# Layer 2's value and gate blocks leave PSUM in one copy; gate on 1024 columns; loops written out; steps in another order

## The chip, the cores and the metric

The kernel runs on one core of one Trainium2 chip. The metric is the device time of one execution in microseconds (us). The engines of a core work side by side, each through its own list of instructions, and wait for one another by semaphores: TensorE (PE: matmuls and transposes; PEld are its weight loads), VectorE (DVE), ScalarE (ACT), GpSimd (POOL) and SyncE (SP), which here issues all DMAs. Matmul results land in PSUM, in banks of 512 fp32 columns by 128 partitions; everything else lies in SBUF.

## The reference

Input x is (2, 2048, 256) fp32: 4096 tokens of 256 features. Four blocks follow one another, each added to x: `x = x + f(layernorm(x))`.

- Layer 1 attention: 16 heads of 16. A sigmoid gate per head and token is cumulated over the tokens, K is weighted with it, and Q is applied to the running sum of K times V.
- Layer 1 ffn: `gelu(x @ w1 + b1) @ w2 + b2`, 256 to 1024 to 256.
- Layer 2 attention (gated linear attention, 4 heads, keys of 32, values of 64):

```
q, k, v = x @ Wq, x @ Wk, x @ Wv;  gk = log_sigmoid(x @ gk_w1 @ gk_w2 + b) / 16
S = exp(gk_t) * S + k_t v_t^T;  o_t = q_t S          (token after token)
g = x @ Wg
o = o * rsqrt(mean(o*o) + eps) * g_norm_w * (g * sigmoid(g));  out = o @ Wo
```

- Layer 2 experts: a router picks 2 of 8 experts for each token; here all 8 are computed for all tokens and weighted, with a ninth, shared one: `silu(x @ wg) * (x @ wu) @ wd`, width 128.

## The kernel before

**Tiling.** The tokens are cut into NU = 8 units of UT = 512 (4 tiles of 128; 4 units for each of the 2 sequences, taken in turn, so unit u has parity p = u % 2). A matrix product in fp32 is made of three passes in the faster fp32r type, high times high, high times low, low times high: helper `mm3`, lines 265, 266 and 267. Every operand that comes out of a computation is therefore split: ACT writes the high part, DVE or POOL the remainder.

**Stages.** Layer 1 runs for all units first, then layer 2. Within a layer, attention of unit u+1 runs beside the ffn (or experts) of unit u; one such pair is a round. The finished x of a round is stored by one DMA (line 1384; it shows as `between<-x` in layer 1, `out<-x` in layer 2). Seven rounds make up a layer: six in a hardware loop of 3 passes with 2 rounds each (`rounds`, line 1286, `Fori` on line 1288), the seventh written out. Between the layers stands the "turn": layer 2 attention of unit 0 beside the ffn of unit 7. At the end the experts of unit 7 run alone.

**Order.** Each unit's work is cut into steps, and `ORDER` (line 1229) has, for each engine and each kind of round, the list in which that engine takes them, written out by hand: `a` is attention of u+1, `b` the ffn or experts of u, `c` attention of the unit after (its layernorm and transposes, ahead of time), `o` the output products of the attention, `d` the down products of the experts, `n` and `m` the first half of the normalisation. Inside the loop, semaphore counts depend on the round and are formed in registers.

The steps that matter here, in layer 2: `b0` statistics of x for the experts (DVE) and 1/sigma (ACT lines 322 and 325); `m0` and `b1` normalise the tiles (DVE line 314), transpose them (PE line 343) and split them (ACT line 357, DVE line 370). `b2` router (PE, then 22 small DVE operations from line 1128 to 1165). `b3` is expert 0, `b4` the transposed routing weights, `b5` to `b12` experts 1 to 8. An expert takes products g and u on PE, Exp, Ln, Exp on g (ACT lines 1108, 1110, 1112), two or three products (DVE lines 1189 to 1205), the high part (ACT line 1100) and the low part `hl` (POOL line 1219), before its down product `d`. `a2` to `a5`: the decay gate "zg" (in a2) and the four blocks vg0 to vg3, one for each token tile, of 512 columns: 256 of values, 256 of gates. `a6` q and k, `a7` transposed k, `a8` to `a12` the four chunks: mask product A (PE line 782, from `qx`, which POOL spreads out on line 1018; DVE line 974 masks it), state increments, outputs; `a10` and `a12` also the norm of the output; `a13` and `a14` its transposes and the product with Wo.

**PSUM.** Each kind of work has a ring of banks, and its uses take the banks in a fixed sequence (`USES`): class `Use` has the semaphores "full" (PE to reader) and "free" (last reader to PE); `claim` is PE's wait for "free". Ring C of layer 2 attention has two banks; the sequence is zg, vg0, vg1, vg2, vg3, q, k, KT, A0, and so on. So q takes the bank that vg2 had, and k the one of vg3.

**The gate.** For block c, `l1_gate_act` (line 877) copies the values out of the bank (line 883), takes Exp of the gates out of the bank (line 884), then Ln and Exp in place in `gg` (lines 886 and 888): sigmoid = exp(-ln(1 + exp(-g))). `l1_gate_dve` (line 891) multiplies it by g, which still lies in the bank, and frees the bank (line 895). POOL multiplies by the norm weight (line 1007), and later the normalised output by the gate (line 1029).

In layer 1, `aR` is a product with the key gate (DVE line 587), `adS` the state increments, `aA..` mask products (PE line 485, DVE line 620), `oo..` output products (PE lines 504 and 509), `bh0` to `bh7` the ffn's first product with gelu (ACT lines 693 and 698, POOL line 732), `bD0` and `bD1` its second.

Of the kernel before, what the change touches and what calls it, by code (L numbers as in the profile page):

```python
# [14 lines left out]
P = 128  # L15
B, L, D = 2, 2048, 256
UT = 512
NT = UT // P
# [78 lines left out]
def build(nc, x, wm1, wm2, wg, wgk, small, scratch, out):  # L97
# [5 lines left out]
    with ctx:  # L103
# [49 lines left out]
        vtok = vgap[:, 0:2, :].rearrange("p a (b d) -> p (a b) d", d=D)  # L153
# [9 lines left out]
        sd = vgap[:, 2:4, :].rearrange("p a (b d) -> p (a b) d", d=D)  # L163
# [42 lines left out]
        gate1 = gg[:, :, :].rearrange("p a (b d) -> p (a b) d", d=D)  # L206
# [670 lines left out]
        def l1_gate_act(act, U, c):  # L877

            u = U[0]
            m = u * NT + c + 1  # L880
            use = Use("l1", u, f"vg{c}")
            use.filled(act)
            act.activation(vtok[:, c, :], use.ps[:, 0:D], ACT.Copy).then_inc(S("l1_v"), 1)
            act.activation(gate1[:, c, :], use.ps[:, D:2 * D], ACT.Exp, scale=-1.0).then_inc(S("l1_g1"), 1)
            act.wait_ge(S("l1_g1"), m)
            act.activation(gate1[:, c, :], gate1[:, c, :], ACT.Ln, bias=1.0).then_inc(S("l1_g2"), 1)
            act.wait_ge(S("l1_g2"), m)
            act.activation(gate1[:, c, :], gate1[:, c, :], ACT.Exp, scale=-1.0).then_inc(S("l1_g3"), 1)

        def l1_gate_dve(dve, U, c):  # L890

            u = U[0]
            use = Use("l1", u, f"vg{c}")
            dve.wait_ge(S("l1_g3"), u * NT + c + 1)
            dve.tensor_tensor(gate1[:, c, :], gate1[:, c, :], use.ps[:, D:2 * D], ALU.mult)\  # L895
               .then_inc(S(use.free), 1)

        def l1_dve(dve, U, s):
# [8 lines left out]
            elif s == 2:  # L907
                l1_gate_dve(dve, U, 0)
            elif s == 3:
# [22 lines left out]
                l1_gate_dve(dve, U, 1)  # L932
            elif s in (4, 5):
                l1_gate_dve(dve, U, s - 2)
# [66 lines left out]
        def l1_pool(pool, U, s):  # L1001
            u, p, q = U
            if 2 <= s <= 5:
                c = s - 2
                Use("l1", u, f"vg{c}").emptied(pool)
                g = gate1[:, c, :].rearrange("p (h v) -> p h v", v=DV)
                pool.tensor_tensor(g, g, bc(col("gnw", DV), 1, [P, H1, DV]), ALU.mult).then_inc(S("l1_gw"), 1)  # L1007
            elif 7 <= s <= 10:
# [7 lines left out]
                else:  # L1016
                    Use("l1", u, f"A{c - 2}").filled(pool)
                pool.tensor_tensor(heads(qx1[:, c % 2, :]), bc(qp[:, c * P:(c + 1) * P], 1, [P, 4, P]),
# [6 lines left out]
        def l1_gated(pool, U, i):  # L1025
            u = U[0]
            pool.wait_ge(S("l1_acc"), u * 2 + 1 + i)
            pool.wait_ge(S("l1_gw"), u * NT + 2 * i + 2)
            pool.tensor_tensor(t3[:, i, :], t3[:, i, :], gg[:, i, :], ALU.mult).then_inc(S("l1_on"), 1)
# [183 lines left out]
        def moe_pool(pool, U, s):  # L1213
            u, p, q = U
            if 5 <= s <= 13:
# [21 lines left out]
            },  # L1237
# [314 lines left out]
```

## Time and profile before

| | us |
|---|---|
| median of 3 runs | 1309.29 |
| lowest, highest | 1308.59, 1310.76 |
| the profiled execution | 1308.96 |
| its span, first to last instruction | 1306.8 |
| mean granted TensorE clock | 0.943 of full speed |

Busy, of that span: PE 1117.8 us, PEld 837.7, DVE 784.2, ACT 542.5, POOL 339.7. The profile is one execution; an engine is busy while an instruction of it runs, and what ended the idle time before an instruction is inferred from semaphore events. The 2.2 us between span and time lie outside the first and last instruction.

### The profile page before, as it was taken

What the parts mean: (1) busy time and instruction counts of PE and PEld (TensorE: products, weight loads), DVE (VectorE), ACT (ScalarE), POOL (GpSimd) and SP (SyncE); (2) the same over time, 40 slices, a digit from 0 to 9 for tenths busy, and PEclk for the clock granted to TensorE, in tenths of its full rate; (3) what the DMA queues carried; (4) which work ended last, traced back from release to release, by engine and by line L of the source; (5) the groups of instructions that cost most, each with busy time, mean ns of one, the idle gap of its engine ahead of it and who ended that gap; (6) DMA issues with size and microseconds to landing.
All of it is one profiled execution on the core that took longest, in us unless ns stands there. A gap on an engine that the chain in (4) does not pass through costs nothing.

```text
span 1306.8 us, 20389 instructions
## 1 busy us (share of the span) xinstructions
PE 1117.8 (86%) x7524; PEld 837.7 (64%) x7524; DVE 784.2 (60%) x1466; ACT 542.5 (42%) x945; POOL 339.7 (26%) x314
## 2 busy tenths in 40 slices
PE   5789898989899899776897896987978988979887
PEld 3366666666657576565676675775766766767666
DVE  5784847484747564664756655755646566556543
ACT  5252525252525252562344343343443443443433
POOL 1232323332232424230221320322212213213112
PEclk9799999998989999896999998998999999989979
DMA  4100000000000000210001001000010000000000
GB/s 145 42 18 1 33 2 34 1 33 2 34 2 33 1 34 2 97 45 33 1 1 34 1 1 34 1 15 18 1 35 1 1 33 1 1 17 1 17 1 17
DMA packets 9601, 26.71 MB, mean 20 GB/s; under 512 B 1184, under 2 KB 1568, under 8 KB 9504
## 3 DMA queue, kind: packets, MB, share of 16 engines
q1 hardware_dynamic: 9504, 25.34, 5.6%
q8 instruction: 70, 1.15, 0.4%
q14 instruction: 27, 0.22, 0.1%
HBM read 16.95 MB, written 8.39 MB: 19 GB/s over the span
## 4 chain that ended last, share of the span: by engine, by line
PE 66%; DVE 19%; ACT 7%; issue 7%; POOL 0%; DMA 0%; DVEq 0%; POOLq 0%; SPq 0%; ACTq 0%
PE psB L265 8%; PE psA L265 8%; PE psB L267 7%; PE psB L266 7%; PE psA L266 7%; PE psA L267 7%; PE psA L485 4%; PE accA L504 3%; DVE t L577 2%; PE psA L782 2%; PE psB L1075 2%; PE accA L509 2%; PE accA L820 2%; DVE st L614 2%; PE psA L343 1%
## 5 line engine op out<-in xcount | busy, mean ns | idle before, releaser
L265 PE MATMUL psB<-xh_b,mh 128*128 128x512 f32 x384 | 165.6, 431 | 14.2 <-DVE hfull L1189 8.8
L1219 POOL TENSOR_TENSOR hl<-hfull,hh 128x512 fp32r<-128x512 f32 x72 | 93.8, 1303 | 253.9 <-ACT hh L1100 253.9
L266 PE MATMUL psB<-xl_b,mh 128*128 128x512 f32 x384 | 153.1, 399 | 0.0
L267 PE MATMUL psB<-xh_b,ml 128*128 128x512 f32 x384 | 153.0, 398 | 0.0
L1100 ACT ACTIVATE hh<-hfull 128x512 fp32r<-128x512 f32 x72 | 45.5, 632 | 165.6 <-DVE hfull L1205 149.4
L641 POOL TENSOR_TENSOR qx<-qp,sm 128x512 f32<-128x512 f32 x64 | 66.2, 1040 | 176.8 <-PE psA L485 77.4
L265 PEld LDWEIGHTS psB<-xh_b,mh 128*128 128x128 f32 x384 | 73.6, 192 | 55.2 <-issue 20.6
L620 DVE TENSOR_TENSOR am<-psA,sm 128x1024 f32<-128x1024 f32 x64 | 77.5, 1221 | 46.5 <-PE psA L485 41.8
L732 POOL TENSOR_TENSOR hl<-hfull,hh 128x512 fp32r<-128x512 f32 x64 | 81.8, 1288 | 17.9 <-ACT hh L698 17.8
L267 PEld LDWEIGHTS psB<-xh_b,ml 128*128 128x128 f32 x384 | 73.6, 192 | 17.0
L266 PEld LDWEIGHTS psB<-xl_b,mh 128*128 128x128 f32 x384 | 73.7, 192 | 15.6 <-issue 3.3
L485 PE MATMUL psA<-qx,kf 64*128 64x512 f32 x256 | 76.8, 693 | 3.6 <-DVE dst L607 2.9
L265 PE MATMUL psA<-mh,hh 128*128 128x256 f32 x256 | 76.4, 298 | 0.1
L265 PE MATMUL psB<-mh,hh 128*128 128x256 f32 x256 | 73.3, 286 | 1.4 <-POOL hl L732 1.4
L727 POOL TENSOR_TENSOR x<-x,sm 128x1024 f32<-128x1024 f32 x8 | 22.4, 2806 | 193.4 <-DVE xn_b L314 193.4
L1007 POOL TENSOR_TENSOR gg<-gg,sm 128x256 f32<-128x256 f32 x32 | 20.7, 656 | 199.1 <-DVE gg L895 199.1
L267 PE MATMUL psA<-mh,hl 128*128 128x256 f32 x256 | 72.1, 282 | 0.0
L266 PE MATMUL psA<-ml,hh 128*128 128x256 f32 x256 | 72.1, 281 | 0.0
L266 PE MATMUL psB<-ml,hh 128*128 128x256 f32 x256 | 71.7, 280 | 0.0
L267 PE MATMUL psB<-mh,hl 128*128 128x256 f32 x256 | 71.7, 280 | 0.0
L557 ACT ACTIVATE oh<-accA 128x512 fp32r<-128x512 f32 x16 | 9.6, 598 | 144.9 <-PE accA L509 144.9
L1189 DVE TENSOR_TENSOR hfull<-ktok,psB 128x512 f32<-128x512 f32 x32 | 21.9, 685 | 66.5 <-ACT ktok L1112 66.5
(260 smaller groups left out, 2944.4 us busy)
## 6 DMA issues: line engine op xcount, KB each, us to landing
x<-in_x SPq DMA_DIRECT2D x8, 512.0 KB, 3.4
between<-x SPq DMA_DIRECT2D x8, 512.0 KB, 2.6
x<-between SPq DMA_DIRECT2D x8, 512.0 KB, 3.8
out<-x SPq DMA_DIRECT2D x8, 512.0 KB, 2.9
hfull<-in_wm SPq DMA_DIRECT2D x6, 256.0 KB, 3.1
x<-in_wm SPq DMA_DIRECT2D x6, 256.0 KB, 3.2
ktok<-in_wm SPq DMA_DIRECT2D x4, 256.0 KB, 2.7
qp<-in_wm SPq DMA_DIRECT2D x3, 256.0 KB, 2.6
```

The lines of the kernel that those rows point to most:

```text
L265: pe.matmul(psum, wh, xh, start=first, stop=False, skip_group_check=True)
L266: pe.matmul(psum, wh, xl, start=False, stop=False, skip_group_check=True)
L267: return pe.matmul(psum, wl, xh, start=False, stop=last, skip_group_check=True)
L485: last = pe.matmul(use.ps[:, g, :], kf[rows, hf, c * P:(c + 1) * P], qx[rows, c % 2, :], start=True, stop=True)
L504: pe.matmul(accA[32 * i:32 * i + 32, c * P:(c + 1) * P], vgap[:, c, v:v + 32], am[:, 2 * (c % 2) + h // 4, h % 4 * P:(h % 4 + 1) * P], sta ...
L509: last = pe.matmul(accA[rows, c * P:(c + 1) * P], st0[rows, p, c, hf, :], qp0[rows, hf, c * P:(c + 1) * P], start=False, stop=c == NT - 1, ...
L577: dve.tensor_tensor_scan(t1[:, hf, :], t1[:, hf, :], zeros[:, 0:1].to_broadcast([P, UT]), cum[:, p, hf:hf + 1], ALU.add, ALU.add).then_inc ...
L620: dve.tensor_tensor(am[:, 2 * (c % 2):2 * (c % 2) + 2, :].rearrange("p g (h t) -> p (g h) t", h=4), use.ps.rearrange("p g (h t) -> p (g h) ...
L641: pool.tensor_tensor(heads(qx[:, c % 2, :]), bc(qp0[:, hf, c * P:(c + 1) * P], 1, [P, 4, P]), bc(col("hm16", 4), 2, [P, 4, P]), ALU.mult). ...
L732: pool.tensor_tensor(hl[:, j, :], hfull[:, j % 2, :], hh[:, j, :], ALU.subtract)\
L1100: act.activation(hh[:, (e - 1) % 2, :], hfull[:, (e - 1) % 2, :], ACT.Copy)\
L1219: pool.tensor_tensor(hl[:, e % 2, :], hfull[:, e % 2, :], hh[:, e % 2, :], ALU.subtract)\
```

## The change

- The values and gates of a block leave PSUM in one ACT copy of 512 columns into `vgap`, which frees the bank. The gates lie there beside the values; the decayed states `sd`, which lay in the second half of `vgap`, go to `gg`.
- When all four blocks are out, ACT takes Exp, Ln and Exp on 1024 columns at once, into `sig1`, which is the storage of `qx`. POOL multiplies the gates by the norm weight and then by the sigmoid, 1024 columns each (step 5). The first `qx` of the unit waits for that.
- DVE has no part in the gate any more.
- The loop over the rounds is a Python loop: all rounds are written out, and counts are constants.
- `ORDER` has other lists for all engines and all three kinds of rounds.

```diff
--- before.py
+++ after.py
@@ -150,7 +150,7 @@
         qp = qp0[:, 0, :]
         qx = sb("qx", [P, 2, 4 * P])
         vgap = sb("vgap", [P, NT, 2 * D])
-        vtok = vgap[:, 0:2, :].rearrange("p a (b d) -> p (a b) d", d=D)
+        vtok = vgap[:, :, 0:D]
         ktok0 = sb("ktok", [P, 2, UT])
         ktok = ktok0[:, 0, :].rearrange("p (c k) -> p c k", k=P)
         am = sb("am", [P, 4, UT])
@@ -160,7 +160,7 @@
         cum = sb("cum", [P, B, 2])
         oh, ol = sb("oh", [P, KT, UT], f32r), sb("ol", [P, KT, UT], f32r)
         st1 = sb("st1", [P, B, D])
-        sd = vgap[:, 2:4, :].rearrange("p a (b d) -> p (a b) d", d=D)
+        sd = gg[:, :, :].rearrange("p a (b d) -> p (a b) d", d=D)
         mid = sb("mid", [P, B, NT + 1])
         dec = sb("dec", [P, NT])
         dmid = sb("dmid", [P, NT])
@@ -203,7 +203,8 @@
 
         cT = hl[0:2 * NE, NF - 1, :]
         qx1 = qx[:, :, :]
-        gate1 = gg[:, :, :].rearrange("p a (b d) -> p (a b) d", d=D)
+        gate1 = vgap[:, :, D:2 * D]
+        sig1 = qx[:, :, :].rearrange("p a (b d) -> p (a b) d", d=D)
         on1 = t3[:, :, :].rearrange("p a (b d) -> p (a b) d", d=D)
 
 
@@ -877,23 +878,21 @@
         def l1_gate_act(act, U, c):
 
             u = U[0]
-            m = u * NT + c + 1
             use = Use("l1", u, f"vg{c}")
             use.filled(act)
-            act.activation(vtok[:, c, :], use.ps[:, 0:D], ACT.Copy).then_inc(S("l1_v"), 1)
-            act.activation(gate1[:, c, :], use.ps[:, D:2 * D], ACT.Exp, scale=-1.0).then_inc(S("l1_g1"), 1)
-            act.wait_ge(S("l1_g1"), m)
-            act.activation(gate1[:, c, :], gate1[:, c, :], ACT.Ln, bias=1.0).then_inc(S("l1_g2"), 1)
-            act.wait_ge(S("l1_g2"), m)
-            act.activation(gate1[:, c, :], gate1[:, c, :], ACT.Exp, scale=-1.0).then_inc(S("l1_g3"), 1)
-
-        def l1_gate_dve(dve, U, c):
-
-            u = U[0]
-            use = Use("l1", u, f"vg{c}")
-            dve.wait_ge(S("l1_g3"), u * NT + c + 1)
-            dve.tensor_tensor(gate1[:, c, :], gate1[:, c, :], use.ps[:, D:2 * D], ALU.mult)\
-               .then_inc(S(use.free), 1)
+            act.activation(vgap[:, c, :], use.ps, ACT.Copy).then_inc(S(use.free), 1)
+            if c == NT - 1:
+                if u == 0:
+                    Use("l0", NU - 1, "W1").filled(act)
+                else:
+                    Use("l1", u - 1, "A3").filled(act)
+                for cc in range(NT):
+                    Use("l1", u, f"vg{cc}").emptied(act)
+                act.activation(sig1, gate1, ACT.Exp, scale=-1.0).then_inc(S("l1_g1"), 1)
+                act.wait_ge(S("l1_g1"), u + 1)
+                act.activation(sig1, sig1, ACT.Ln, bias=1.0).then_inc(S("l1_g2"), 1)
+                act.wait_ge(S("l1_g2"), u + 1)
+                act.activation(sig1, sig1, ACT.Exp, scale=-1.0).then_inc(S("l1_g3"), 1)
 
         def l1_dve(dve, U, s):
             u, p, q = U
@@ -904,8 +903,6 @@
             elif s == 1:
                 norm_dve(dve, "l1", U, (2, 3))
                 xt_dve(dve, "l1", u)
-            elif s == 2:
-                l1_gate_dve(dve, U, 0)
             elif s == 3:
                 dve.wait_ge(S("l1_la"), u + 1)
                 Use("l1", u, "zg").emptied(dve)
@@ -929,9 +926,6 @@
                 dve.wait_ge(S("l1_rel"), u + 1)
                 dve.tensor_scalar(t2[:, 0, :], t2[:, 0, :], SPREAD * GATE_NORM, -SPREAD * GATE_NORM, ALU.min,
                                   ALU.max).then_inc(S("l1_ex"), 1)
-                l1_gate_dve(dve, U, 1)
-            elif s in (4, 5):
-                l1_gate_dve(dve, U, s - 2)
             elif s == 6:
                 use = Use("l1", u, "q")
                 use.filled(dve)
@@ -1000,11 +994,14 @@
 
         def l1_pool(pool, U, s):
             u, p, q = U
-            if 2 <= s <= 5:
-                c = s - 2
-                Use("l1", u, f"vg{c}").emptied(pool)
-                g = gate1[:, c, :].rearrange("p (h v) -> p h v", v=DV)
-                pool.tensor_tensor(g, g, bc(col("gnw", DV), 1, [P, H1, DV]), ALU.mult).then_inc(S("l1_gw"), 1)
+            if s == 5:
+                pool.wait_ge(S("l1_g1"), u + 1)
+                g = gate1.rearrange("p c (h v) -> p c h v", v=DV)
+                pool.tensor_tensor(g, g, col("gnw", DV).unsqueeze(1).unsqueeze(1).to_broadcast([P, NT, H1, DV]), ALU.mult)\
+                    .then_inc(S("l1_gw"), 1)
+                pool.wait_ge(S("l1_gw"), u * 2 + 1)
+                pool.wait_ge(S("l1_g3"), u + 1)
+                pool.tensor_tensor(gate1, gate1, sig1, ALU.mult).then_inc(S("l1_gw"), 1)
             elif 7 <= s <= 10:
                 c = s - 7
                 Use("l1", u, "q").emptied(pool)
@@ -1015,6 +1012,7 @@
                         Use("l1", u - 1, f"A{c + 2}").filled(pool)
                 else:
                     Use("l1", u, f"A{c - 2}").filled(pool)
+                pool.wait_ge(S("l1_gw"), u * 2 + 2)
                 pool.tensor_tensor(heads(qx1[:, c % 2, :]), bc(qp[:, c * P:(c + 1) * P], 1, [P, 4, P]),
                                    bc(col("hm32", H1), 2, [P, 4, P]), ALU.mult).then_inc(S("l1_qx"), 1)
                 if c == 3:
@@ -1025,8 +1023,9 @@
         def l1_gated(pool, U, i):
             u = U[0]
             pool.wait_ge(S("l1_acc"), u * 2 + 1 + i)
-            pool.wait_ge(S("l1_gw"), u * NT + 2 * i + 2)
-            pool.tensor_tensor(t3[:, i, :], t3[:, i, :], gg[:, i, :], ALU.mult).then_inc(S("l1_on"), 1)
+            pool.wait_ge(S("l1_gw"), u * 2 + 2)
+            o = t3[:, i, :].rearrange("p (c d) -> p c d", d=D)
+            pool.tensor_tensor(o, o, gate1[:, 2 * i:2 * i + 2, :], ALU.mult).then_inc(S("l1_on"), 1)
 
 
 
@@ -1228,30 +1227,30 @@
 
         ORDER = {
             "l0": {
-                "pe": "aK aZ aV bxT aR aQ bh0 bh1 bh2 aKT bh3 adS bh4 aA00 aA01 bh5 oo00 aA02 oo01 aA03 bh6 oo02 "
-                      "oo03 aA10 bh7 aA11 aA12 oo10 oo11 aA13 oo12 bD0 cxT oo13 bD1 aW0 aW1",
-                "act": "aK bln aZ bxT aV aR agate akw bh0 aKT bh1 bh2 bh3 bh4 aout0 bh5 bh6 bh7 cln aout1 cxT",
-                "dve": "bln aZ bxn ascan bxT aR agate akw aQ cln adS aA00 aA01 aA02 aA03 aout0 aA10 aA11 aA12 aA13 "
-                       "cxn bD0 aout1 cxT bD1 aW0 aW1",
-                "pool": "bxT aA00 aA01 bh0 bh1 aA02 bh2 aA03 bh3 aA10 aA11 bh4 aA12 aA13 bh5 bh6 bh7",
+                "pe": "aK aZ aV bxT aR aQ bh0 bh1 bh2 aKT bh3 bh4 adS aA00 aA01 bh5 bh6 oo00 aA02 aA03 oo01 oo02 "
+                      "bh7 oo03 aA10 aA11 bD0 oo10 aA12 aA13 oo11 cxT oo12 oo13 bD1 aW0 aW1",
+                "act": "aK bln aZ aV bxT aR agate akw bh0 bh1 aKT bh2 bh3 bh4 bh5 bh6 bh7 aout0 cln aout1 cxT",
+                "dve": "bln aZ bxn ascan aR bxT agate akw aQ cln adS aA00 aA01 aA02 aA03 aout0 aA10 aA11 aA12 cxn "
+                       "aA13 bD0 aout1 cxT bD1 aW0 aW1",
+                "pool": "bxT bh0 aA00 bh1 aA01 bh2 aA02 bh3 aA03 bh4 aA10 bh5 aA11 bh6 bh7 aA12 aA13",
             },
             "l1": {
-                "pe": "b0 a2 b1 a3 a4 b2 b3 a5 a6 b4 b5 a7 a8 a9 b6 d0 a10 o0 o1 d1 b7 o2 a11 a12 b8 d2 d3 b9 b10 "
-                      "d4 o3 d5 b11 d6 a13 c0 b12 c1 b13 a14 d7 d8",
-                "act": "a2 b0 b1 b2 a3 a4 a5 a6 b3 b4 b5 a7 b6 a8 a9 a10 a11 b7 b8 c0 b9 b10 a12 b11 a13 b12 c1 "
-                       "b13 b14 b15 a14",
-                "dve": "b0 a2 m0 b1 a3 b2 a4 a5 b3 b4 a6 a7 a8 b5 a9 b6 a10 b7 c0 b8 n0 a11 b9 b10 a12 b11 a13 c1 "
+                "pe": "b0 a2 b1 a3 a4 a5 b2 b3 a6 b4 b5 a7 a8 b6 a9 d0 o0 b7 a10 d1 o1 b8 a11 d2 o2 b9 a12 o3 d3 "
+                      "b10 d4 c0 a13 b11 d5 b12 c1 d6 a14 d7 b13 d8",
+                "act": "b0 a2 b1 a3 b2 b3 b4 a4 a5 a6 b5 b6 a7 a8 b7 c0 a9 a10 a11 b8 b9 a12 b10 a13 a14 b11 b12 "
+                       "c1 b13 b14 b15",
+                "dve": "b0 m0 b1 a2 a3 a4 a5 b2 b3 b4 a6 b5 a7 a8 c0 b6 a9 b7 a10 a11 b8 b9 a12 b10 n0 a13 b11 c1 "
                        "b12 b13 a14 b14 b15",
-                "pool": "a2 b0 a3 a4 b1 a5 b2 a6 a7 b3 a8 b4 b5 a9 b6 a10 b7 a11 c0 b8 b9 b10 b11 a12 a13 b12 b13 "
-                        "c1 a14 b14 b15",
+                "pool": "a2 a3 a4 b0 b1 a5 a6 b2 c0 b3 a7 a8 b4 b5 a9 b6 b7 a10 a11 b8 b9 a12 b10 a13 b11 b12 b13 "
+                        "c1 b14 a14 b15",
             },
             "turn": {
-                "pe": "a0 bxT a1 a2 a3 bh0 bh1 bh2 a4 bh3 a5 bh4 bh5 bh6 bh7 bD0 bD1 a6 a7 a8 a9 o0 a10 o1 a11 o2 "
-                      "o3 a12 a13 c1 a14",
-                "act": "bln a0 a1 bxT a2 a3 c0 bh0 bh1 bh2 bh3 bh4 bh5 bh6 bh7 a4 a5 a6 a7 a8 a9 a10 a11 a12 a13 "
-                       "c1 a14",
-                "dve": "bln a0 bxn N0 a1 bxT c0 a2 a3 a4 n0 a5 bD0 a6 a7 a8 a9 a10 a11 a12 bD1 a13 c1 a14",
-                "pool": "c1 a0 bxT bh0 bh1 bh2 bh3 bh4 bh5 a1 bh6 a2 bh7 a3 a4 a5 a6 a7 a8 a9 a10 a11 a12 a13 a14",
+                "pe": "bxT bh0 bh1 a0 bh2 a1 bh3 bh4 bh5 a2 bh6 bh7 a3 a4 a5 bD0 bD1 a6 a7 a8 a9 o0 a10 o1 a11 o2 "
+                      "a12 o3 a13 c1 a14",
+                "act": "bln bxT a0 bh0 bh1 a1 bh2 bh3 bh4 bh5 a2 a3 bh6 bh7 a4 a5 a6 a7 a8 a9 a10 c0 a11 a12 a13 "
+                       "a14 c1",
+                "dve": "bln a0 bxn bxT N0 a1 a2 c0 a3 a4 a5 bD0 a6 a7 a8 a9 a10 n0 a11 a12 a13 c1 bD1 a14",
+                "pool": "a0 bxT bh0 bh1 bh2 bh3 a1 a2 bh4 bh5 a3 bh6 a4 bh7 a5 a6 a7 a8 c1 a9 a10 a11 a12 a13 a14",
             },
         }
 
@@ -1285,7 +1284,7 @@
 
             def rounds(a, b):
                 edge(a, "rounds", None)
-                with eng.Fori(0, (NU - 2) // 2) as i:
+                for i in range((NU - 2) // 2):
                     for r in range(2):
                         edge(a, "round", (2 * i + r, r, i))
                         run(beside(name, a, (2 * i + r + 1, 1 - r, i + r), b, (2 * i + r, r, i),
@@ -1345,7 +1344,7 @@
         def _(sp):
             def load(src, U):
                 u, p, q = U
-                sp.dma_start(x0[:, p, :, :], src[bass.ds(u, 1)].rearrange("a p j d -> p (a j) d"))\
+                sp.dma_start(x0[:, p, :, :], src[u:u + 1].rearrange("a p j d -> p (a j) d"))\
                   .then_inc(S(f"ld{p}"), 16)
 
             def piece(i):
@@ -1381,7 +1380,7 @@
                     else:
                         sp.wait_ge(S("accB_free"), at("accB_free", u * 2 + 2))
                     dst_ = scratch if kind == "ffn" else out
-                    sp.dma_start(dst_[bass.ds(u, 1)].rearrange("a p j d -> p (a j) d"), x1[:, p, :, :])\
+                    sp.dma_start(dst_[u:u + 1].rearrange("a p j d -> p (a j) d"), x1[:, p, :, :])\
                       .then_inc(S(f"sto{p}"), 16)
 
             load(x, unit(0))
```

## Rows read from the trace of the kernel before

**Rows 1.** The page's first part: busy us, share of the span, instructions.
```profile
PE 1117.8 (86%) x7524; PEld 837.7 (64%) x7524; DVE 784.2 (60%) x1466; ACT 542.5 (42%) x945; POOL 339.7 (26%) x314
```

**Rows 2.** Timeline of SP, stores of finished units: start us, us, engine, line, operation.
```profile
262.74 0.35 SPq L1384 DMA_DIRECT2D between<-x  x1
...
329.49 0.35 SPq L1384 DMA_DIRECT2D between<-x  x1
...
397.85 0.35 SPq L1384 DMA_DIRECT2D between<-x  x1
...
699.58 0.36 SPq L1384 DMA_DIRECT2D out<-x  x1
...
787.96 0.36 SPq L1384 DMA_DIRECT2D out<-x  x1
...
879.99 0.35 SPq L1384 DMA_DIRECT2D out<-x  x1
```

**Rows 3.** Waits of PE, 611 to 1149 us: in total, times, longest us.
```profile
PE psA L265 <- DVE gg L895: 24.7, 6, 4.4
PE psB L343 <- DVE xn_b L314: 22.4, 10, 3.9
PE psA L265 <- DVE xl_a L370: 7.8, 6, 1.3
PE psA L265 <- issue: 7.7, 4, 2.0
PE psB L265 <- DVE hfull L1189: 5.7, 6, 1.0
```

**Rows 4.** Timeline of PE before and behind the wait for L895.
```profile
808.00 0.39 PE L266 MATMUL psA<-gl,xh_a 128*128 128x512 f32 x1
808.23 0.39 PE L267 MATMUL psA<-gh,xl_a 128*128 128x512 f32 x1
...
814.05 0.63 PE L266 MATMUL psA<-xl_a,gh 128*128 128x512 f32 x1
814.48 0.63 PE L267 MATMUL psA<-xh_a,gl 128*128 128x512 f32 x1
```

**Rows 5.** Timeline of DVE and ACT, 868 to 912 us: last of the statistics, 1/sigma.
```profile
880.16 0.17 DVE L301 SCALAR_TENSOR_TENSOR mv_b<-df_b,mv_b 128x4 f32<-128x4 f32 x1
...
883.71 0.28 ACT L322 ACTIVATE rs_b<-mv_b,cst 128x4 f32<-128x4 f32 x1
```

**Rows 6.** Groups by line: busy us, mean ns of one; then idle before.
```profile
L727 POOL TENSOR_TENSOR x<-x,sm 128x1024 f32<-128x1024 f32 x8 | 22.4, 2806 | 193.4 <-DVE xn_b L314 193.4
...
L1108 ACT ACTIVATE ktok<-psB 128x512 f32<-128x512 f32 x32 | 19.1, 598 | 21.7 <-PE psB L267 21.7
...
L587 DVE TENSOR_TENSOR kf<-kf,psA 128x1024 f32<-128x1024 f32 x8 | 9.7, 1212 | 0.0
...
L545 ACT ACTIVATE t<-gg,cst 128x1024 f32<-128x1024 f32 x8 | 9.2, 1151 | 0.3
```

**Rows 7.** PE in layer 1: its waits, 131 to 523.6 us; a timeline row.
```profile
PE accA L504 <- DVE am L620: 15.9, 6, 2.9
PE psB L265 <- DVE xl_b L370: 4.5, 6, 0.8
...
494.29 0.65 PE L504 MATMUL accA<-am,vgap 128*32 128x128 f32 x16 [1.35 <-DVE am L620]
```

**Rows 8.** The loop's line: durations in ns, min/median/max.
```profile
L1288 PEldq COMPARE_BRANCH  x6: 76/3296/3552, 196.5 to 1145.8; - x6
```

**Rows 9.** Timeline of DVE and POOL, 262 to 332 us.
```profile
287.05 0.15 DVE L293 TENSOR_TENSOR mv_a<-st_a 128x4 f32<-128x4 f32 x1
287.12 1.26 DVE L294 TENSOR_TENSOR mv_a<-st_a 128x4 f32<-128x4 f32 x1
...
287.06 2.54 POOL L732 TENSOR_TENSOR hl<-hfull,hh 128x512 fp32r<-128x512 f32 x2
```

**Rows 10.** The page's third part: queue, packets, MB, share of 16 engines.
```profile
q8 instruction: 70, 1.15, 0.4%
```

## The prediction

> **What bounds the kernel now.** I read the page's busy shares first: TensorE (PE) works 86% of the span [rows 1]. The other four engines have slack everywhere, so the question is only what ends PE's idle time. Next I cut the run into rounds at the stores of the finished unit. A round of layer 2 (attention of unit u+1 beside the experts of unit u) takes 88.38 us, the next one 92.03; a round of layer 1 (attention of u+1 beside the ffn of u) takes 66.75 or 68.36 [rows 2]. There are six rounds of each layer in a loop of 3 x 2, plus one written out behind the loop.
>
> Then the waits of PE over the six looped rounds of layer 2 [rows 3]. Two tower over the rest: 24.7 us in 6 waits for the gate multiply L895, 22.4 us in 10 for the normalisation L314. Under them stand 7.8 (the bank that the transposed x leaves), 7.7 us of "issue" in 4 pieces, and 5.7 for the experts' sigmoid product. The reader is to see two things. First, L895's wait falls where matrix q claims its PSUM bank: layer 2's ring C has two banks and a value/gate block keeps its bank through an ACT copy, three ACT passes and a DVE multiply. Second, the price is more than the gap: behind the gap PE issues 512-column matmuls every 0.43 us (814.05 to 814.48) where it had issued one every 0.23 (808.00 to 808.23) [rows 4]. That is the granted clock at 1.2 instead of 2.4 GHz, for nine matmuls here: 9 x 0.20 = 1.8 us. So a wait of 4.4 costs some 6.2.
>
> The wait for L314 has an ACT cause. DVE has the variance ready at 880.16 + 0.17, ACT forms 1/sigma only at 883.71 [rows 5]: in ACT's order step a2 (decay gate, then the first block's sigmoid) stands before b0.
>
> **Part 1: one copy empties the bank.** Before: ACT copy and Exp out of the bank, Ln and Exp in place, then DVE. After: one 512-column copy, of the kind of L1108, 0.60 us [rows 6]. DVE loses four multiplies a unit; DVE is no bound, so I count nothing for that. ACT's 12 passes of 256 columns become 3 of 1024, about 1.15 each by L545 [rows 6], 3.5 us together, behind the last copy. Queued behind them on ACT are the high part of expert 0 and the sigmoid of expert 1; PE fills g1 some 5 us after q's bank is free, so the 0.6 + 3.5 lie beside its work.
>
> Now the new order at that place. PE: b1, vg1, vg2, vg3, router, expert 0 (g0, u0), then q. ACT: copies of vg0 and vg1, router, the three passes of expert 0, the decay factors, and only then the copy of vg2, whose bank q needs. From g0 full to that bank free: three 512-column passes of about 0.6 (1.9, hand-overs included), decay factors, one tiny and two of 512 columns, 1.4, copy 0.6: 3.9 us. PE covers u0, 6 matmuls x 0.23 = 1.4. So a wait of 2.5 us is left. Gain there: 4.4 - 2.5 = 1.9, and the slow matmuls' 1.8 if a gap of 2.5 doesn't lower the clock. Bounds: 0 to 6.2; I take 3.0, between 1.9 and 3.7.
>
> **Part 2: what the gate now does behind the bank.** Exp starts when all four blocks are copied, 0.6 after q's bank is free; sigmoid ready 3.5 later. POOL multiplies by the norm weight meanwhile, then by the sigmoid: two passes of 1024 columns, nearest row L727 with 2.81 us [rows 6], against four short ones before. The sigmoid lives in qx, so the first qx (about 1.0) comes behind both passes: 0.6 + 3.5 + 2.8 + 1.0 = 7.9 us after q is claimed. PE needs that qx at a8, after q and k (12 x 0.23 = 2.8), the routing transposes (about 1.5 with their wait), expert 1 (12 x 0.23 + 0.5 = 3.3) and the transposes of k (0.6): 8.2 us. It is a tie. Cost 0 to 3 us a round; I take 0.3. Nothing else on POOL is near its limit: it is busy 26% of the span [rows 1]. But hl of expert 0 is queued behind both qx, and PE's first down product waits for it; it is issued one expert later, so I count nothing.
>
> **Part 3: layer 2's order.** b0 moves ahead of a2 on ACT, and DVE no longer has the first gate multiply in front of the normalisation. ACT started 883.71 - 880.33 = 3.4 us late; without that the wait falls from 3.9 (the longest of [rows 3]) to 0.5, and with it the slow stretch behind it (a further 1.5 to 1.9): gain 3.4 to 5.3, I take 4.5. d6 now stands between the transposes of the next x and the output product (covers the 1.3 wait of 7.8/6), and a down product stands between most experts (covers the 0.96 of 5.7/6) [rows 3]: 0 to 2.3, I take 1.8. Other steps are exchanged whose effect I can't order by hand; for those I set -1.0 (bounds -3 to 0).
>
> Sum of a layer 2 round: 3.0 - 0.3 + 4.5 + 1.8 - 1.0 = 8.0 us, bounds 4 to 11. It holds for the six looped rounds and the one behind: 7 x 8.0 = 56 (28 to 77).
>
> **Part 4: layer 1's order.** PE waits 15.9 us in 6 for the causal mask product L620, up to 2.9 each [rows 7]. The new order has one more ffn product (6 x about 0.28 = 1.7 us) ahead of the first output product, and the state increment a product later, so DVE isn't waited for there. After a gap of 1.35 the same 16 matmuls take 0.65 us, at full clock [rows 7]. So 2.9 becomes about 1.0 and the slow stretch (I put it at 2.4 us by the same factor of two over some 4 us) goes too: +4.3. Against it, DVE now does the product with R before the low half of ffn's transposed x: L587 is 1.21 us [rows 6], and PE already waits 4.5/6 = 0.75 there [rows 7], so -1.2. Net 3.1, bounds 0 to 5; six looped rounds 18, the written-out one (its gap was 1.35 only) 1: 19 us (0 to 32).
>
> **Part 5: the loop written out.** Each loop has two jumps back and one exit. PE's branch takes 3.30 us in the median of six, 0.08 at the least [rows 8], and PE shows 7.7 us of "issue" in 4 pieces around two jumps [rows 3]. In wall time: rounds of layer 2 with a jump are 92.03 - 88.38 = 3.65 longer [rows 2]; the two together give 7.3. In layer 1 the round with the jump is 68.36 - 66.75 = 1.6 longer, two give 3.2. Sum 10.5 (7, for layer 2 alone, to 15, at the full price of layer 2 for all four). The register arithmetic goes too; it stands before waits that last longer, so nothing.
>
> The Trainium skill ("Runtime: NRT & Kernel Launch", Instruction fetch mechanics) says that a taken branch leaves the stretch of code that was fetched ahead and must wait for a fetch, while straight code is fetched ahead with the cost mostly hidden. Branch row and rule agree; what the rule adds is that the longer program should not pay.
>
> **Part 6: turn and tail.** The turn puts ffn's transposes and h0 before layer 2's; it takes away part of a wait for the same normalisation, and pays one more activation table load. I take 2 (bounds -3 to 6). In the tail, experts alone, down products now separate neighbours that waited about 1 us: 2 (0 to 3).
>
> **Sum.** 56 + 19 + 10.5 + 4 = 89.5 us. The profiled execution took 1308.96 with a span of 1306.8; the new span is 1217.3 and the time 1219.5. The median before, 1309.29, is 0.3 above the profiled one, so I say 1220. All best bounds: 77 + 32 + 15 + 9 = 133, 1176; all worst: 28 + 0 + 7 - 3 = 32, 1277.
>
> **Rivals.**
> *POOL holds DVE.* At 287.12 a DVE operation on 4 columns takes 1.26 us where its neighbour took 0.15 at 287.05, and it ends as POOL's 1.27 us pass of 287.06 (two passes in 2.54) ends [rows 9]. So some DVE operations wait for the whole POOL operation. POOL's two new passes hold 2.8 us each. If DVE's small routing chain or state updates meet them, up to 5.6 us a round arrive on DVE; with half on the path, 7 x 2.8 = 20 us: 1240, and 1260 with all. For it: the passes lie right where DVE works for the experts. Against it: most of DVE's work there reads PSUM, and the 22 small routing steps end before, by my schedule.
> The Trainium skill ("SBUF — State Buffer", Who interferes with whom) says that a VectorE instruction with two SBUF inputs and a GpSimd one that reads SBUF exclude each other for a whole instruction, whoever is first. Rows 9 agree for the SBUF-only operations.
> *The wait only moves.* q's bank waits for ACT behind expert 0, and the tie at a8 is lost by 3 us, and layer 1 gives nothing: 7 x 4 + 10.5 + 4 = 42.5 us, 1266. For it: 2.5 us of wait computed, near the 2.9 after which layer 1's matmuls were slow. Against: every term there has slack of a microsecond on DVE.
> *Slower: code fetch on the straight path.* If written-out code stalled PE as the jump does, 1.9 us a piece (7.7/4), it would turn the sign from 89.5/1.9 = 47 stalls on; with 55 of them 1324 us. Against it: all 7.7 us of such stalls of the looped rounds are 4 pieces at two jumps, none within a round [rows 3], though a round's code is fetched anew each time: 1.15 MB of instructions came in over the run [rows 10].
> *It doesn't do what it says.* If PE's q still waited for a gate result, part 1 would give nothing: 7 x 3.0 less, 1241. The copy alone raises the free semaphore, so I give that nearly nothing.
>
> **Chances.** Forecast as told 0.55; POOL holds DVE 0.22; the wait only moves 0.15; code fetch 0.04; the remaining 0.04 for small gains under 30 us, half of them within the noise. A measurement of this kernel can tell about 0.2% (2.6 us) from no change. Faster 0.94, within it 0.02, slower 0.04. Range for 8 in 10: 1190 (better bounds of layer 2 and 1 half reached) to 1266 (close to the second rival).
>
> **What would show it.** In the changed profile: PE's wait for L895 gone, and a wait of about 2.5 us for an ACT copy of vgap before q's first matmul; the L314 wait in layer 2 under 1 us; no "issue" pieces of 1.9 us on PE; rounds of layer 2 about 80 us, all alike; of layer 1 about 62.5; L504's gap near 1 us and its 16 matmuls at 0.65. Wrong would be: a POOL wait in front of a8 of several microseconds, granted clock no higher than before, DVE operations of 2.8 us, or layer 1 rounds still at 65.

## The result and the profile after

The changed kernel takes 1201.43 us in the median of 4 runs (1199.38 to 1202.17), the kernel before 1310.03 beside it: a ratio of 0.9159, 95% interval 0.9125 to 0.9193. The forecast was 1220, range 1190 to 1266. The profiled execution has a span of 1200.2 us.

The page's first part, and of its fourth the chain's shares by engine:

```profile
PE 1084.6 (90%) x7524; PEld 833.8 (69%) x7524; DVE 749.7 (62%) x1434; ACT 540.6 (45%) x874; POOL 353.9 (29%) x298
...
PE 76%; DVE 13%; ACT 6%; issue 3%; POOL 1%; DMA 0%; DVEq 0%; POOLq 0%; SPq 0%; ACTq 0%
```

PE issues the same 7524 matmuls, in 33 us less of busy time than in [rows 1]: the same work at a higher clock (0.960 granted in the mean, 0.943 before). The other 73 of the 106.6 us of span are idle time of PE that is gone. The stores of finished units, from SP's timeline:

```profile
188.50 0.33 SPq L1383 DMA_DIRECT2D between<-x  x1
...
249.99 0.33 SPq L1383 DMA_DIRECT2D between<-x  x1
...
741.52 0.34 SPq L1383 DMA_DIRECT2D out<-x  x1
...
820.52 0.34 SPq L1383 DMA_DIRECT2D out<-x  x1
...
898.08 0.34 SPq L1383 DMA_DIRECT2D out<-x  x1
```

From store to store a round of layer 2 takes 79.0 to 79.3 us (one 77.6), of layer 1 61.5 to 61.8; before 88.4 to 88.7 without a jump of the loop and 92.0 with one, and 65.4 to 68.4 ([rows 2] shows two of each). The last round of each layer is shorter in every kernel and is left out of such figures. Cut at SP's marks, the 106.6 us of span came from: seven rounds of layer 2, 624.0 to 548.2 (-75.8); seven of layer 1, 454.8 to 427.6 (-27.2); tail 72.0 to 67.9 (-4.1); prologue -1.1; and the turn 87.3 to 88.8 (+1.5). Waits of PE over the six rounds of layer 2, and over layer 1 (in us, times, longest):

```profile
PE psA L266 <- ACT vgap L883: 11.1, 6, 2.3
PE psB L1074 <- DVE hl L1199: 5.2, 6, 0.9
PE psB L344 <- DVE xn_b L315: 4.3, 12, 0.7
PE psA L344 <- DVE xn_a L315: 2.3, 6, 0.4
PE psA L266 <- DVE xl_a L371: 0.3, 1, 0.3
...
PE psB L266 <- DVE xl_b L371: 17.0, 7, 2.5
PE accA L505 <- DVE am L621: 3.8, 3, 1.6
```

Against [rows 3]: the 24.7 of the gate multiply are 11.1 for an ACT copy; the 22.4 of the normalisation 4.3; of xl_a 7.8, 0.3 are left; "issue" is gone, and so is the 5.7 behind L1189. In layer 1, over all seven rounds, 18.8 behind the mask product became 3.8, and 5.3 behind xl_b grew to 17.0 ([rows 7] has 15.9 and 4.5 in six of them).

### The profile page after: what moved, and what is told of

It is laid out like the page before. It is cut to its first block, busy times and chain, and to the rows that moved or that the text cites. A ratio compares the mean times of both kernels' runs of the same rounds, so it can differ in the third digit from the quotient of the medians.

```text
span 1200.2 us, 18978 instructions
## 1 busy us (share of the span) xinstructions
PE 1084.6 (90%) x7524; PEld 833.8 (69%) x7524; DVE 749.7 (62%) x1434; ACT 540.6 (45%) x874; POOL 353.9 (29%) x298
## 4 chain that ended last, share of the span: by engine, by line
PE 76%; DVE 13%; ACT 6%; issue 3%; POOL 1%; DMA 0%; DVEq 0%; POOLq 0%; SPq 0%; ACTq 0%
PE psB L266 11%; PE psB L268 10%; PE psB L267 10%; PE psA L266 8%; PE psA L268 7%; PE psA L267 7%; PE psA L486 5%; PE accA L505 3%; DVE t L578 2%; PE psA L783 2%; PE accA L821 2%; PE psB L1074 2%; PE accA L510 2%; PE psA L344 2%; PE psA L776 1%
## 5 line engine op out<-in xcount | busy, mean ns | idle before, releaser
L268 PE MATMUL psB<-xh_b,ml 128*128 128x512 f32 x384 | 157.9, 411 | 0.0
L267 PE MATMUL psB<-xl_b,mh 128*128 128x512 f32 x384 | 157.1, 409 | 0.0
L621 DVE TENSOR_TENSOR am<-psA,sm 128x1024 f32<-128x1024 f32 x64 | 76.7, 1218 | 63.0 <-PE psA L486 57.2
L266 PEld LDWEIGHTS psB<-xh_b,mh 128*128 128x128 f32 x384 | 76.3, 199 | 51.0 <-DVE xl_b L371 25.0
L268 PEld LDWEIGHTS psB<-xh_b,ml 128*128 128x128 f32 x384 | 76.2, 198 | 18.2
L267 PEld LDWEIGHTS psB<-xl_b,mh 128*128 128x128 f32 x384 | 76.6, 200 | 14.8
L266 PE MATMUL psA<-mh,hh 128*128 128x256 f32 x256 | 83.2, 325 | 0.0
L694 ACT ACTIVATE hfull<-psB,sm 128x512 f32<-128x512 f32 x64 | 43.7, 683 | 57.0 <-PE psB L268 35.1
L486 PE MATMUL psA<-qx,kf 64*128 64x512 f32 x256 | 65.3, 625 | 0.0
L1000 POOL TENSOR_TENSOR vgap<-vgap,sm 128x1024 f32<-128x1024 f32 x8 | 16.0, 2000 | 161.0 <-ACT qx L891 161.0
```

The lines of the kernel that those rows point to most:

```text
L266: pe.matmul(psum, wh, xh, start=first, stop=False, skip_group_check=True)
L267: pe.matmul(psum, wh, xl, start=False, stop=False, skip_group_check=True)
L268: return pe.matmul(psum, wl, xh, start=False, stop=last, skip_group_check=True)
L486: last = pe.matmul(use.ps[:, g, :], kf[rows, hf, c * P:(c + 1) * P], qx[rows, c % 2, :], start=True, stop=True)
L621: dve.tensor_tensor(am[:, 2 * (c % 2):2 * (c % 2) + 2, :].rearrange("p g (h t) -> p (g h) t", h=4), use.ps.rearrange("p g (h t) -> p (g h) ...
L694: act.activation(hfull[:, j % 2, :], use.ps, ACT.Gelu, bias=col("b1", NF)[:, j:j + 1])\
```

## Experiments

Each row gives the median, and the ratio to the kernel before with its 95% interval. The kernels ran in groups, each beside the kernel before, whose median was 1310.0 to 1310.6 in the first groups and 1308.3 in the last (order_old, act_a4_early, combined, pool_third_pass). Between groups the ratios are to be compared.

| kernel | us | ratio |
|---|---|---|
| changed | 1201.4 | 0.9159 (0.9125-0.9193) |
| unroll_only | 1297.4 | 0.9903 (0.9882-0.9925) |
| order_old | 1295.0 | 0.9903 (0.9868-0.9938) |
| loop_kept | 1225.1 | 0.9344 (0.9309-0.9380) |
| gate_old | 1321.7 | 1.0084 (1.0052-1.0116) |
| l1_old_order | 1275.2 | 0.9729 (0.9710-0.9749) |
| l0_old_order | 1224.6 | 0.9350 (0.9319-0.9381) |
| turn_old_order | 1197.8 | 0.9146 (0.9112-0.9179) |
| l0_xl_first | 1203.4 | 0.9189 (0.9159-0.9218) |
| turn_prep_later | 1197.6 | 0.9145 (0.9114-0.9177) |
| act_a4_early | 1224.5 | 0.9366 (0.9343-0.9389) |
| combined | 1222.6 | 0.9359 (0.9335-0.9383) |
| pool_third_pass | 1204.0 | 0.9211 (0.9186-0.9236) |

**unroll_only**: the kernel before, with the loops written out.

```diff
-                with eng.Fori(0, (NU - 2) // 2) as i:
+                for i in range((NU - 2) // 2):
...
```

> The kernel before with nothing changed but the loops written out. My theory: only the taken jumps go, two in each layer, 3.65 us each in layer 2 and 1.6 each in layer 1: 10.5 us less, about 1299, and no round without a jump changes (layer 2 rounds all 88.4). Rival 1: register arithmetic stood on the path, then rounds without a jump get shorter too and the whole is 1290 or less. Rival 2: straight code stalls on its fetch, then it is 1305 or more.

13.0 us less. All rounds of layer 2 take 88.6 to 88.9 us from store to store, as those without a jump did: the register arithmetic cost nothing there. In layer 1 four of the five between the first six stores stand at 65.3, one at 66.7. Rival 2 is out. The theory's sum is 2.5 short, but the parts are other ones: in the profiles layer 2 gives 6.0 us where 7.3 were expected, and layer 1 7.0 where 3.2 were, partly in rounds without a jump (66.75 became 65.26). So the first rival stays open for layer 1.

**loop_kept**: the reverse edit on the changed kernel.

> The changed kernel with the hardware loop kept (and the gate's wait naming two of the four blocks, which covers the others). My theory: 10.5 us of jumps come back, 1212; two rounds of layer 2 have two PE gaps of about 1.9 us without a releaser. Rival: the shorter rounds of the new order expose the jump fully or register waits too, 1218 or more. Rival: the jump is hidden now, 1203.

23.7 us more, not 10.5: the first rival. PE's waits in the six looped rounds of layer 2:

```profile
PE psA L266 <- ACT vgap L883: 9.9, 6, 2.3
PE psB L1074 <- DVE hl L1199: 5.2, 6, 0.9
PE psA L266 <- issue: 4.2, 2, 2.2
PE psA L268 <- issue: 3.4, 2, 2.2
```

The gaps are 7.6 us, no more than in [rows 3]. But stores stand 86.2 and 84.4 us apart in the rounds with a jump, against 77.1 to 78.7: 7 us a jump. Before the change a jump fell beside a wait for the normalisation that was there anyway, and shortened it. PE before, in a round without a jump and in one with it:

```profile
704.77 1.10 PE L343 MATMUL psB<-sm,xn_b 128*128 128x128 f32 x4 [3.90 <-DVE xn_b L314]
...
796.73 2.31 PE L343 MATMUL psB<-sm,xn_b 128*128 128x128 f32 x8 [2.96 <-DVE xn_b L314]
```

Now nothing absorbs it, and the matmuls behind run slow. That is layer 2, 12.3 us longer in the profile. The other half, 13.3 us, lies in layer 1: its two rounds with a jump are 3.2 and 4.8 us longer, the other five 0.7 to 2.1 except the first, which is 0.3 shorter. PE's waits show 4.2 us of jumps there and 3.4 more for L621; how much of the rest is register arithmetic on other engines stays open.

**gate_old and l1_old_order**: the changed kernel with the old gate, and with the old order of layer 2. **order_old**: with all three old orders, so new gate and written-out loops alone.

```diff
# gate_old, ACT, each block
-            act.activation(vgap[:, c, :], use.ps, ACT.Copy).then_inc(S(use.free), 1)
+            act.activation(vtok[:, c, :], use.ps[:, 0:D], ACT.Copy).then_inc(S("l1_v"), 1)
+            act.activation(gate1[:, c, :], use.ps[:, D:2 * D], ACT.Exp, scale=-1.0).then_inc(S("l1_g1"), 1)
...
# l1_old_order
-                "act": "b0 a2 b1 a3 b2 b3 b4 a4 a5 a6 b5 ...
+                "act": "a2 b0 b1 b2 a3 a4 a5 a6 b3 b4 b5 ...
```

> The changed kernel's orders and written-out loops, with the gate as before (three passes and a DVE multiply hold the bank). My theory: the new order of layer 2 needs the short hold of the bank, since blocks 1 to 3 follow one another on PE; PE waits for the DVE gate multiply again, more than once in a round, and rounds of layer 2 take 86 us or more: 1250 or above. Rival: the orders carry the gain by themselves, 1215 or less.

> The changed kernel with layer 2's order as before. My theory: the wait for the gate multiply is gone, but 1/sigma is late again on ACT and PE waits about 3 us for the normalisation with slow matmuls behind it: rounds of layer 2 take about 85 us instead of 79, 1243. Rival: the copy alone gives everything in layer 2, 1205 or less. Rival: ACT's three passes of 1024 columns in front of expert 0 stall PE in the old order, 1260 or more.

> The changed kernel with all three orders as before: the new gate and the written-out loops alone. Theory from the runs so far (gate and order of layer 2 only pay together): 1275.2 with layer 2's order old, plus the 23.2 of layer 1's order, minus the 3.6 of the turn's: 1295, the same as the loops written out alone (1297.4) within the noise. Rival: the parts add up singly, the gate alone is worth 20 us or more, 1277 or less.

This is where the gain sits. The new orders with the old gate are slower than the kernel before, by 0.8%. The new gate in the old orders is worth nothing that can be told: its ratio is that of the loops written out alone, 0.9903. Its waits of PE in layer 2 are 11.0 us fewer (71.9 for 82.9), but PE is busy 8.7 us longer with the same matmuls, at a granted clock of 0.93 for 0.96. With the new gate in place, layer 2's order gives 74 us (l1_old_order against the changed kernel). In gate_old PE waits for the gate multiply 59.4 us in 23, since blocks 1 to 3 follow one another and each needs a bank back, and again for the routing weights (20.6 in 8); its rounds of layer 2 take 91.6 to 93.1 us and its turn 108.8 instead of 88.8. In l1_old_order the bank wait is gone and rounds still take 88.4 to 89.1 us, 1275 in all: the rival of 1260 or more, not the 1243 of the theory. Its timeline, ACT, then DVE, then POOL, then PE:

```profile
777.58 1.06 ACT L891 ACTIVATE qx<-vgap 128x1024 f32<-128x1024 f32 x1
778.67 1.06 ACT L893 ACTIVATE qx<-qx 128x1024 f32<-128x1024 f32 x1
779.77 1.06 ACT L895 ACTIVATE qx<-qx 128x1024 f32<-128x1024 f32 x1
780.73 0.58 ACT L1107 ACTIVATE qp<-psB 128x512 f32<-128x512 f32 x1
...
778.78 1.99 DVE L1164 TENSOR_TENSOR cwr<-cw,cwr 128x32 fp32r<-128x32 f32 x1
782.73 0.69 DVE L1188 TENSOR_TENSOR hfull<-qp,psB 128x512 f32<-128x512 f32 x1 [1.97 <-ACT qp L1111]
...
778.72 2.00 POOL L1000 TENSOR_TENSOR vgap<-vgap,sm 128x1024 f32<-128x1024 f32 x1 [23.85 <-ACT qx L891]
...
780.91 0.60 PE L1059 MATMUL psB<-sm,cwr 128*16 128x128 f32 x4 [1.28 <-DVE cwr L1164]
784.88 0.76 PE L1074 MATMUL psB<-hl,selr 16*128 16x512 f32 x1 [3.37 <-DVE hl L1199]
```

The wait moved. The three long ACT passes stand before expert 0's sigmoid (L1107 at 780.73); DVE waits 1.97 for it, then PE 3.37 for the routing weights (L1074), which DVE copies behind expert 0's products. The wait for the normalisation, up to 2.7 us, is there too. And a DVE operation on 32 columns (L1164) takes 1.99 us beside POOL's pass of 2.00, and PE waits 1.28 for it.

**act_a4_early**: I tried to take away the 11.1 us left for the ACT copy. **combined** adds turn_prep_later.

```diff
-                "act": "b0 a2 b1 a3 b2 b3 b4 a4 a5 a6 b5 ...
+                "act": "b0 a2 b1 a3 b2 a4 b3 b4 a5 a6 b5 ...
```

> The changed kernel, with ACT's step a4 (decay factors, copy of the third value/gate block) ahead of expert 0's sigmoid instead of behind it, in layer 2's order. My theory: PE's q finds its bank free, the wait for the ACT copy (11.1 us in 6, up to 2.3) and the slow stretch around it go: 1.5 to 3 us in each of 7 rounds, 1185. Rival: expert 0's sigmoid is 1.8 us later and PE waits for c0 instead: 1199 to 1203.

> The changed kernel with both: ACT's a4 ahead of expert 0's sigmoid, and the first four weight pieces of the turn behind ffn's transposed x. If both work alone they add: 1185 - 4 = 1181. If only the turn's works: 1197.5.

23 us slower, nearly all of it in layer 2 (571.2 us against 548.2 in the profiles; by the ratios, which come from different groups, the kernel is 27 slower); combined is 21 slower than the changed kernel, with the same loss in layer 2 (570.5) and the turn at 85.8. The wait for the copy went, and q ran at full clock. But now everything on ACT is earlier, and POOL's gate passes come while DVE still works on the routing. DVE and POOL of act_a4_early; POOL and the last routing steps of the changed kernel; DVE and POOL in combined's first round:

```profile
844.46 0.18 DVE L1157 RECIPROCAL dn<-dn 128x4 f32<-128x4 f32 x1
844.67 1.69 DVE L1159 TENSOR_TENSOR cw<-cw,dn 128x32 f32<-128x32 f32 x1
846.40 0.18 DVE L1162 CAST cwr<-cw 128x32 fp32r<-128x32 f32 x1
846.62 2.33 DVE L1164 TENSOR_TENSOR cwr<-cw,cwr 128x32 fp32r<-128x32 f32 x1
...
844.32 2.00 POOL L1000 TENSOR_TENSOR vgap<-vgap,sm 128x1024 f32<-128x1024 f32 x1 [19.20 <-ACT qx L891]
846.56 2.34 POOL L1004 TENSOR_TENSOR vgap<-vgap,qx 128x1024 f32<-128x1024 f32 x1 [0.24 <-ACT qx L895]
```

```profile
837.76 2.00 POOL L1000 TENSOR_TENSOR vgap<-vgap,sm 128x1024 f32<-128x1024 f32 x1 [20.72 <-ACT qx L891]
...
836.57 0.19 DVE L1159 TENSOR_TENSOR cw<-cw,dn 128x32 f32<-128x32 f32 x1
836.79 0.18 DVE L1162 CAST cwr<-cw 128x32 fp32r<-128x32 f32 x1
837.01 0.19 DVE L1164 TENSOR_TENSOR cwr<-cw,cwr 128x32 fp32r<-128x32 f32 x1
```

```profile
598.61 1.99 DVE L1162 CAST cwr<-cw 128x32 fp32r<-128x32 f32 x1
...
598.56 2.00 POOL L1000 TENSOR_TENSOR vgap<-vgap,sm 128x1024 f32<-128x1024 f32 x1 [29.85 <-ACT qx L891]
```

L1159 ends at 846.36, within 0.04 of POOL's first pass; L1164 starts 0.06 behind the start of the second and ends 0.05 behind its end. That adds 1.50 + 2.14 = 3.6 us to the routing, and PE waits 4.30 for it (25.5 us in 7 over layer 2), with matmuls of 512 columns 0.43 us apart behind it. The rounds follow the holds: 81.9 to 82.2 us where both steps are held, 79.7 in the one where L1164 alone is (1.96 us), 79.0 in the changed kernel, where neither is. The CAST of act_a4_early ran between the two passes and so says nothing; the one of combined began 0.05 behind the start of a pass, took 1.99 instead of 0.18, and ended with it. A RECIPROCAL inside the first pass took 0.18 as ever, and the operations with an input in PSUM took 0.69 beside POOL's passes as elsewhere. In the changed kernel the first pass starts 0.56 after the routing has ended. This is the rule of the Trainium skill that the prediction weighed ("SBUF — State Buffer", Who interferes with whom): two SBUF inputs against a GpSimd operation that reads SBUF, whole instruction against whole instruction. These runs agree for the two routing steps of that kind, in that they are held and in the moment of release. They show more than this sentence says: a CAST with one SBUF input was held as well.

**pool_third_pass**: one more POOL pass over the gate.

```diff
+                pool.tensor_tensor(gate1, gate1, zeros[:, 0:1].unsqueeze(1).to_broadcast([P, NT, D]), ALU.add).then_inc(S("l1_gw"), 1)
```

> The changed kernel with one more pass of POOL over the gate (zero is added, 1024 columns) between the two. In the changed profile the first qx ends at 843.6 and PE takes it at 844.7, so 1.1 us are to spare. My theory: the pass takes about 2.1 us, PE waits about 1 us at a8 in each round of layer 2, 8 us in all: 1209. Rival (POOL holds DVE): 2.1 us and more come on in each round, 1218 or above. Rival (POOL off the path): 1201.

2.6 us more by the medians and 6.8 by the ratios (0.9211 against 0.9159, whose intervals overlap); in the profiles layer 2 is 4.1 us longer. The 8 of the theory were a little high, and 1218 is out. The pass takes 1.90 us, and PE waits for qx 3.6 us in 5. The routing isn't held: L1166, the same step two lines further down, takes 0.19 in all rounds. So POOL's chain is near PE, as the forecast had it, and 1.9 us more on it cost about 0.6 us a round; 3.6 us of held DVE cost 3.3.

**l0_old_order**, **turn_old_order**: one order each as before.

> The changed kernel with layer 1's order as before. In the changed kernel layer 1 rounds take 61.6 us against 65.4 to 68.4. My theory: the order is worth about 4 us in each of six rounds, nothing in the seventh, and part of the prologue: 1201 + 24 = 1225, with the wait of PE for L621 at 2.9 us and slow matmuls behind it. Rival: the written-out loop gives part of it (register waits on the path in layer 1), then 1215 or less.

> The changed kernel with the turn's order as before. The turn took 87.3 us before (store at 523.55 to load at 610.86) and takes 88.8 now. My theory: the new order of the turn loses 4.8 us where ffn's first product waits for the low half of x behind four weight pieces, and wins 3 elsewhere: 1.5 less with the old order, 1200. Rival: the old order with the new gate is worse than before since the gate's passes meet the gelu's table loads, 1205 or more.

Layer 1's order is worth 23.2 us, as expected (21.7 of it in layer 1's rounds, which take 65.3 to 66.7 again); PE's waits for L621 are 19.0 us again. The turn takes 85.9 us in its old order and 88.8 in the new; the medians differ by 3.6 us with overlapping intervals, so the times alone don't show it.

**l0_xl_first**, **turn_prep_later**: repairs of the two places that got worse.

```diff
# l0_xl_first, DVE in layer 1
-                "dve": "bln aZ bxn ascan aR bxT agate ...
+                "dve": "bln aZ bxn ascan bxT aR agate ...
# turn_prep_later
-            first["xT"] = steps.index(("ffn", unit(NU - 1), "xT"))
+            first["xT"] = steps.index(("ffn", unit(NU - 1), "xT")) + 1
```

> The changed kernel with one step moved: in layer 1 DVE makes the low half of ffn's transposed x before the product with R, as before the change. My theory: PE's wait for it falls from 2.4 to about 1.2 us, and the 18 matmuls behind it are no longer partly slow: 2 us in each of 7 rounds, 1187. Rival: the product with R is then late for the key chain, PE waits for the transposes of K instead, and nothing is won: 1199 to 1203.

> The changed kernel with the first four weight pieces of layer 2 split behind ffn's transposed x of the turn, not before it. My theory: PE's wait of 4.8 us in the turn falls to about 2, with the slow stretch behind it 3 to 4 us less: 1197.5. Rival: the pieces are then late for something else in the turn, no change: 1201.

The first fails: PE's waits over layer 1 in that run were

```profile
PE accA L505 <- DVE am L621: 11.8, 8, 1.6
PE psB L266 <- DVE xl_b L371: 9.2, 7, 1.3
PE psA L486 <- POOL qx L642: 3.2, 7, 0.5
PE psA L465 <- DVE kf L598: 3.0, 7, 0.4
```

8 us less before ffn's product, 8 more before the first output product and 6 at two new places: DVE is late as a whole here, and the order chooses where PE notices. The second works in its place (the turn falls from 88.8 to 85.0, PE's wait of 4.8 there to 1.9), and the median of 1197.6 is the lowest seen beside turn_old_order's; it can't be told from the changed kernel by the times.

## Why the prediction came out as it did

The mechanism and the sign were right, 89.5 us forecast and 108.6 measured. With unroll_only as the middle, the profiles give 69.8 us for the seven rounds of layer 2 (56 forecast), 20.2 for layer 1 (19), 11.6 for the loop (10.5), 3.0 for turn and tail (4), and 2.1 ahead of layer 1 that no part has. Most of the miss is layer 2.

- *Part 1, bank.* Right in kind; 2.5 us of wait forecast, 1.07 to 2.3 found. PE's waits at this place fell by 16.9 us over seven rounds, 2.4 each for the 1.9 computed. What it did not say is that the edit is worth nothing without the order, nor the order without it: I had priced part 1 at 3.0 us a round by itself (21 us), and order_old gives nothing over unroll_only. The rival "it doesn't do what it says" took the same 21 us for the loss if q still waited for a gate result, 1241; gate_old, where it does, takes 1321.7, since vg2 and vg3 wait too and the turn with them.
- *Part 2, the tie at a8.* Mis-sized a little: POOL's passes take 2.00 and 2.37, not 2.81, and ACT's 1.06, not 1.15. The first qx ends 1.1 us before PE asks for it. A third pass costs 3 to 7 us in all.
- *Part 3, layer 2's order.* The normalisation wait fell to 0.7 at most, d6 and the down products cover what they were said to cover. Against unroll_only a round is 10.0 us shorter in the mean, not 8.0: 2.4 of waits for the bank (1.9 forecast), 3.5 for the normalisation (3.4), 2.3 behind xl_a and L1189 (1.8, with 2.3 as its best bound), and 1.9 of PE's busy time, the slow matmuls (2.2). The term that was furthest off is the -1.0 for the steps I could not order: no such loss appeared, nor the -0.3 of the tie. The bounds of 4 to 11 are narrower than their terms: those add up to -2.6 and 13.8.
- *Part 4, layer 1.* Right: 65.3 (unroll_only) to 61.5 is 3.8, forecast 3.1. The product with R before xl_b cost more than 1.2: waits for it rose from 5.0 to 17.0 us over seven rounds, 1.7 each. Those for L621 fell from 18.5 to 3.8, 2.1 each for the 1.9 forecast; three small ones (L597, ACT's L533, L607) of 6.8 together are no longer listed, which no term has, and PE's busy time fell by 10.4 us, 1.5 a round where 2.4 was put for the slow stretch. One more ffn product covers 1.4 us (6 matmuls 0.23 apart), not 1.7. So the sum is right by terms that were off both ways.
- *Part 5, the loop.* 10.5 forecast, 13.0 from the old orders, but 23.7 from the new ones. In layer 2 the price of a jump was read from rounds that hid part of it (3.65, and 7 in the new order). In layer 1 it was read from a single pair of rounds, 1.6, and the loop cost 7.0 there in the old orders and 13.3 in the new, in part without a jump; the cause stays open.
- *Part 6.* Tail right in sign (4.1 less for 2, against the kernel before), turn wrong: 1.5 us more where 2 less were put. I saw that h0 was moved forward but not that the first four weight pieces hang on the same step and delay xl_b: a wait of 4.77 us.
- *Rivals.* "POOL holds DVE" did not happen: the small routing steps end before, as the schedule had it, but by 0.56 us, a distance that the prediction did not work out. That is partly luck. With one ACT step elsewhere it costs 23 us, against the 20 worked out for it. "The wait only moves" happened in l1_old_order. Code fetch on the straight path: no "issue" wait is among PE's in either layer.

## What to carry to other kernels

Releasing a buffer early and issuing its users back to back are one change: test them together, since each alone measured nothing or a loss here. When an edit makes a POOL pass longer, look up which DVE operations with all their inputs in SBUF run beside it, and keep the short links of a dependent chain away from it. The price of a stall, read where another wait absorbs part of it, can be too low for the tuned kernel.

## What the runs showed of the hardware that I had not expected

PE's clock fell without a long gap. In the changed kernel PE waits 0.33 and 0.34 us, runs 24 matmuls of 8 columns (828.1 to 830.8), then full ones. They are followed here to q's first; the last row is q's first in the round before.

```profile
831.69 0.39 PE L267 MATMUL psB<-xl_b,mh 128*128 128x512 f32 x1
831.92 0.53 PE L268 MATMUL psB<-xh_b,ml 128*128 128x512 f32 x1
832.25 0.63 PE L266 MATMUL psB<-xh_b,mh 128*128 128x512 f32 x1
...
836.08 0.50 PE L266 MATMUL psA<-xh_a,gh 128*128 128x512 f32 x1 [1.07 <-ACT vgap L883]
...
756.95 0.79 PE L266 MATMUL psA<-xh_a,gh 128*128 128x512 f32 x1 [2.26 <-ACT vgap L883]
```

Behind five full matmuls the spacing goes from 0.23 to 0.43 us (granted clock 0.50, the level of 1.2 GHz), and back to 0.23 at 836.42. The narrow matmuls don't explain it by themselves: the same ones, in the same order, stand in the rounds from 662.5, 741.5, 898.1 and 977.1, and there the clock stays at 1.00 through all twelve full matmuls behind them. Why it falls in some rounds and not in others stays open.

The fall cost nothing, for the round from 820.52 is the short one of 77.6 us. PE ran slowly while ACT was on its way to the copy of vg2, so that 1.07 us of waiting were left, and q and k ran at full clock. In the round before, PE came early and waited 2.26, and q's first seven matmuls then stood 0.59 and six times 0.43 us from the next. The four rounds named above all wait 2.3 us and take 79.0 to 79.3. So the wait left at the bank costs about 1.4 us more behind it.
